# First stage: the next layer's taps ahead of the next rows, later weight package and tap store, a last turn of its own; last loop: sums one turn later

## The edit

- First stage, ScalarE and VectorE: the next pair's `a1` taps come ahead of the next rows `x`.
- GpSimd waits for the first three blocks of rows (`s_x0` at 96) before it loads package 0; package 1 and the store of the second block's forward taps (`fw1d`) move to the third turn, and the wait for that store moves behind the routing. The load of rows for a scatter is split off as `scatter_rows`, so that the last pair's comes ahead of two packages.
- The eighth turn has an order of its own: TensorE turns the pair before ahead of its first `apply`, gates and ranks it ahead of the second; the two composites of this turn are each placed half by SyncE and half by ScalarE.
- The last shared tile's sum and save are moved behind the first steps of the chosen experts' tiles.
- `SUMS`: one sum in place of two in the last loop's first turn, each later sum moved accordingly.

```diff
         ENDS = {1: 2, 3: 3, 5: 4}
-        SUMS = {0: (9, 10), 1: (11, 12), 2: (13, 14), 3: (15,)}
+        SUMS = {0: (9,), 1: (10, 11), 2: (12, 13), 3: (14, 15)}
...
-        def place_kernel(eng, c, g):
+        def place_kernel(eng, c, g, pairs=(0, 1)):
...
             hold(eng, s_a0, NG * c + g + 1)
-            for pair in range(2):
+            for pair in pairs:
                 for b in range(2):
...
             load_x(2)
-            sp.wait_ge(s_fw[1], 1)
-            sp.dma_start(fw1d, fw[1][:, :, :].rearrange("p k n -> p (k n)")).then_inc(s_fw_out, 16)
             for i in range(NB):
...
                         load_x(2 * i + 3 + u)
+                    if i == 2 and u == 1:
+                        sp.wait_ge(s_fw[1], 1)
+                        sp.dma_start(fw1d, fw[1][:, :, :].rearrange("p k n -> p (k n)")).then_inc(s_fw_out, 16)
+                    if i == NB - 1 and u == 0:
+                        place_kernel(sp, 0, 2 * i + 1, (1,))
                     keep_crow(2 * i + u)
                     if i + 1 < NB and u == 0:
-                        place_kernel(sp, 0, 2 * i + 2)
+                        place_kernel(sp, 0, 2 * i + 2, (0, 1) if i + 2 < NB else (0,))
...
                 if 0 < i < NB:
-                    place_kernel(act, 0, 2 * i + 1)
+                    place_kernel(act, 0, 2 * i + 1, (0, 1) if i < NB - 1 else (0,))
                 if n < NB:
+                    a1_high(act, n)
                     x_high(act, 0, 2 * i + 2)
-                    a1_high(act, n)
+                else:
+                    for u in range(2):
+                        xt_high_of(act, 0, 2 * i - 2 + u)
                 conv_rows(act, 0, 2 * i)
-                if i > 0:
+                if 0 < i < NB - 1:
                     for u in range(2):
...
                     a0_high(act, 0, 2 * n)
+                    if n == NB - 1:
+                        place_kernel(act, 0, 2 * n, (1,))
                     x_high(act, 0, 2 * i + 3)
+                else:
+                    gate_tanh(i - 1)
                 conv_rows(act, 0, 2 * i + 1)
-                if i > 0:
+                if 0 < i < NB - 1:
                     gate_tanh(i - 1)
...
                         x_tile_of(h + 1, 0)
-                save(n - 1, 1, ytok, 2 * n - 1)
...
                 silu(h0, 0)
+                save(h0 - 1, 1, ytok, NG - 1)
                 with act.Fori(0, n - 1) as i:
...
                     bias_sums(pe, 1, 0)
+                if n == NB:
+                    pe.wait_ge(s_logit, i - 1)
+                    for u in range(2):
+                        turn_rows(pe, 0, 2 * i - 2 + u)
                 apply(pe, 0, 2 * i)
...
                     back1(pe, n)
-                if i > 1:
+                if 1 < i < NB - 1:
                     pe.wait_ge(s_logit, i - 1)
-                if i > 0:
+                if 0 < i < NB - 1:
                     for u in range(2):
...
                     back0(pe, 2 * n)
+                else:
+                    gate(i - 1)
+                    ranks(i - 2, 3, (224, 480))
                 apply(pe, 0, 2 * i + 1)
...
                     bias_sums(pe, 1, 2)
-                if i > 0:
+                if 0 < i < NB - 1:
                     gate(i - 1)
...
                     back0(pe, 2 * n + 1)
-                if i > 1:
+                if 1 < i < NB - 1:
                     ranks(i - 2, 3, (224, 480))
...
                 if n < NB:
+                    a1_low(dve, n)
                     x_low(dve, 0, 2 * i + 2)
-                    a1_low(dve, n)
                 if i == 0:
...
                         part()
-                rows_and_x(n - 1, 1)
...
                 xt_low(h0, 1)
+                rows_and_x(h0 - 1, 1)
                 gated(h0, 0)
...
+            pool.wait_ge(s_x0, 96)
             load_pack(0)
-            load_pack(1)
             pool.wait_ge(s_edges, 1)
...
             pool.wait_ge(s_squared, 2)
-            pool.wait_ge(s_fw_out, 16)
             pool.wait_ge(s_k3[1], 1)
...
-            def scatters(i):
+            def scatter_rows(i):
                 for u in range(2):
...
                     pool.dma_start(prow[:, u, :], xtok[g * P:(g + 1) * P, :]).then_inc(s_pool_in[u], 16)
+
+            def scatters(i):
                 hold(pool, s_slots, i + 2)
...
                         early_piece(2 * i + u)
+                if i == 2:
+                    load_pack(1)
                 if i > 1:
+                    scatter_rows(i - 2)
                     scatters(i - 2)
             for i in (NB - 3, NB - 2):
+                scatter_rows(i)
                 scatters(i)
+            scatter_rows(NB - 1)
             pool.wait_ge(s_conv[0], NG)
...
             pool.wait_ge(s_route, 1)
+            pool.wait_ge(s_fw_out, 16)
             for m in range(EARLY_PACKS, 4):
```

## What the kernel has to compute

```python
out = _layer(out, style, weights[i], biases[i], mod_w[i], mod_b[i], typ)  # same, upsample, same, downsample
...
# first block, after its convolution
scores = jax.nn.sigmoid(x @ gate_w.T) + bias
topk_w, topk_idx = jax.lax.top_k(scores, TOPK)
...
z = jax.nn.silu(g) * u
zw = z * cw.T[:, :, None]
out = jnp.einsum('eti,ehi->th', zw, Wd)
out = out + jax.nn.silu(x @ Sg.T) * (x @ Su.T) @ Sd.T
```

## Baseline

| | |
|---|---|
| median of 3 runs | 985.79 us (984.18 to 986.06) |
| profiled execution, own time | 995.48 us |
| its span | 993.6 us |
| TensorE busy (matmul) | 889.6 us, 90% |
| VectorE busy | 458.7 us, 46% |
| ScalarE busy | 351.4 us, 35% |
| GpSimd busy | 474.5 us, 48% |
| share of TensorE in the chain that ended last | 70% |

### Profiler output for the unedited kernel

One profiled execution on the slowest core, in us unless ns is written; L12 is line 12 of the kernel. 1 busy time (PEld: TensorE's weight loads), 2 busy tenths in 40 slices (PEclk: granted clock), 3 DMA queues, 4 the chain that ended last, 5 costly groups with the idle time before them and its releaser, 6 DMA issues.

```text
span 993.6 us, 17408 instructions
## 1 busy us (share of the span) xinstructions
PE 889.6 (90%) x4998; PEld 764.7 (77%) x4999; DVE 458.7 (46%) x1348; ACT 351.4 (35%) x923; POOL 474.5 (48%) x456
## 2 busy tenths in 40 slices
PE   4978899789897999999969999999968776999997
PEld 4878899788675777777757777777768675889996
DVE  6725444434552333332312323233357844766665
ACT  2434644332221334343313333333334230324331
POOL 3414334456388772269699940000156652552431
PEclk9989998879998999999979999999999875979998
DMA  7296798968997674647667533433369687795651
GB/s 171 65 258 174 210 287 258 265 222 285 319 331 209 178 224 124 170 135 229 177 176 222 165 106 106 106 106 106 117 190 297 197 248 210 210 256 149 174 151 64
DMA packets 117441, 189.86 MB, mean 191 GB/s; under 512 B 19728, under 2 KB 59664, under 8 KB 117008
## 3 DMA queue, kind: packets, MB, share of 16 engines
q1 hardware_dynamic: 67264, 79.76, 30.4%
q0 software_dynamic: 24288, 75.81, 25.8%
q10 hardware_dynamic: 25840, 33.70, 9.7%
HBM read 108.66 MB, written 59.57 MB: 169 GB/s over the span
## 4 chain that ended last, share of the span: by engine, by line
PE 70%; DVE 11%; DMA 6%; POOL 4%; issue 3%; ACT 2%; ACTq 2%; SPq 2%; POOLq 0%; DVEq 0%
PE bank L719 52%; PE bank L729 5%; PE bank L1239 4%; DVE csum L1837 3%; PE bank L837 3%; PE bank L737 2%; DMA x_tile<-in_x 2%; PE bank L1257 2%; ACTq L401 2%; SPq L401 1%; DMA gath<-tile_y,yslot 1%; POOL pack L2002 1%; PE bank L738 1%; POOL gath L2110 1%; POOL composite L401 1%
## 5 line engine op out<-in xcount | busy, mean ns | idle before, releaser
L719 PE MATMUL bank<-pack,xT 128*128 (+1 forms) x1332 | 368.1, 417 | 15.2 <-POOL pack L2002 8.6
L719 PEld LDWEIGHTS bank<-pack,xT 128*128 128x128 f32 x1332 | 244.1, 195 | 62.1 <-issue 15.0
L719 PE MATMUL bank<-pack,zT 128*128 (+1 forms) x570 | 149.7, 398 | 6.8 <-DVE zT L1745 6.7
L1740 DVE TENSOR_TENSOR xT<-bank,xT 128x512 fp32r<-128x512 f32 x95 | 65.5, 691 | 188.9 <-ACT xT L979 188.8
L719 PE MATMUL bank<-xin,composite 128*128 128x256 f32 x960 | 132.5, 300 | 11.2 <-DMA composite<-kernels 8.7
L719 PEld LDWEIGHTS bank<-xin,composite 128*128 128x128 f32 x960 | 128.4, 211 | 13.7 <-DMA composite<-kernels 10.4
L729 PE MATMUL bank<-A,back_taps 128*128 128x224 f32 (+2 forms) x720 | 110.2, 310 | 29.3 <-DVE A L668 21.2
L719 PEld LDWEIGHTS bank<-pack,zT 128*128 128x128 f32 x570 | 104.0, 188 | 37.7 <-issue 10.3
L729 PEld LDWEIGHTS bank<-A,back_taps 128*128 128x128 f32 x720 | 102.3, 203 | 33.0 <-DVE A L668 23.4
L2051 POOL DMA_INDIRECT sorted_x<-prow,slot x64 | 63.3, 988 | 76.1 <-DVE slot L1578 42.6
L2002 POOL TENSOR_TENSOR pack<-rawp,pack 128x1552 fp32r<-128x1552 f32 (+1 forms) x28 | 92.1, 3288 | 3.2
(11 more groups left out here) (297 smaller groups left out, 1146.8 us busy)
## 6 DMA issues: line engine op xcount, KB each, us to landing
tin<-sorted_x SPq DMA_DIRECT2D x79, 256.0 KB, 3.1
tile_y<-ty ACTq DMA_DIRECT2D x79, 256.0 KB, 3.6
rawp<-in_packs POOLq DMA_DIRECT2D x53, 256.0 KB, 5.5
rawp<-in_packs POOLq DMA_DIRECT2D x12, 528.0 KB, 7.6
composite<-kernels SPq DMA_DIRECT2D x72, 80.0 KB, 2.3
raw<-in_packs POOLq DMA_DIRECT2D x20, 256.0 KB, 6.2
composite<-kernels ACTq DMA_DIRECT2D x56, 80.0 KB
xrow<-in_x SPq DMA_DIRECT2D x16, 256.0 KB
```

The source lines that it names most:

```text
L719: mm = pe.matmul(dst, lhs(p), rhs(q), start=start and k == 0, stop=stop and k == n - 1)
L1740: tt(xT[:, u, 1, :, :].rearrange("p c t -> p (c t)"), bank[6 + u][:, :], xT[:, u, 0, :, :].rearrange("p c t -> p (c t)").bitcast(F), SUB). ...
```

## Measured

Faster: a run takes 1.5% less time than it did.

The changed kernel takes 970.51 us (967.55 to 973.65, 4 runs) against 985.92 us (984.18 to 986.92) for the kernel before: a ratio of 0.9846, with a 95% interval of 0.9806 to 0.9886. The profiled execution of after took 968.44 us.

What follows compares the result with a forecast made beforehand. TensorE was taken to bound the kernel over most of its span. Gains of 6 + 2 + 4 + 9.5 - 1.5 = 20 us, less 4 us given back, left 16 us: 970 us, range 961 to 979.

Steps and rivals of the forecast that it cites:

- 8 us from the last loop: Last loop: the wait for xT nearly all goes, about 9.5 us, less 1.5 us added to waits for hwT.
- 9.5 us from that wait: Last loop: without sum 10 in the first turn, nearly all of TensorE's 10.4 us wait for xT goes.
- 1.5 us that the later turns pay for hwT: Last loop, fourth turn: one sum more ahead of its low-rank rows can add 1.5 us to waits for hwT.
- 12 us won in the first stage, 4 us given back: First stage: gains of 6, 2 and 4 us, less 4 us for package 1 and the tap store in busy turns.
- the first was forecast at 6 us: First stage, before back0: taps put first and packages later bring back about 6 us of TensorE's unnamed wait.
- The 2 us at the waits for A: First stage: the same order of taps and packages saves 2 us of the 7.5 us of waits for A.
- The last turn, forecast at 4 us: First stage's last turn: two-queue composites, earlier turned rows and gating cut waits for composites and picked, about 4 us together.
- the term for what is given back: First stage: package 1 and tap store fall into turns with DMA engines about 0.9 busy, delaying composites and rows; 4 us lost.

## Review

### Why the prediction was right in its number, and where not

The prediction was 970 us and the kernel took 970.5 us, but by another sum than the one forecast. The prediction took 8 us from the first stage (12 won, 4 given back) and 8 us from the last loop; the runs give the edits of the first stage about nothing and the last loop nearly all.

**The main cause, shown: one sum less in the last loop's first turn.** With the new table of sums as the only edit the kernel before took 972.1 us against 983.1 us, a ratio of 0.9879 (0.9822 to 0.9936); with every other edit but this one it took 982.6 us, a ratio of 1.0005 (0.9973 to 1.0036). Through the change TensorE's wait for xT, the turned rows that VectorE hands it, falls to 0.5 us; it was 10.4 us before and 12.6 us in the run without the new table. VectorE had stood 11.77 us at the sum of block 10, whose gather GpSimd issues only behind a composite's placing, and xT stood behind that sum in VectorE's program. The table alone gained 11 us and the full change 15.4 us (ratio 0.9846, 0.9806 to 0.9886); the two intervals overlap, so it is not shown that the other edits add anything to it.

**The idle time of the last loop was sized right.** The prediction counted 9.5 us from that wait less 1.5 us that the later turns pay for hwT, the turned rows of the low-rank part, 8 us in all. Measured by TensorE's idle time in the loop: 24.1 us before against 15.7 us with the new table alone (8.4 us), and 25.5 us without the table against 15.9 us with it (9.5 us). The waits for hwT rose from 4.3 to 6.0 us, by 1.7 us.

**What the sum left out there: TensorE's clock.** The prediction priced idle time alone. The same matmuls of the last loop keep TensorE busy 160.5 us without the new table and 155.2 us with it, 5.3 us less. In the trace of before, which took 995.5 us, the clock was 0.62 in the stretch that holds the wait and 0.50 for the 11 us behind it, which is the lower level, 1.2 GHz; with the full change it was 1.00 there, 2.4 GHz. The windows of before around the wait (start and end, length, busy us of PE, PEld, DVE, ACT and POOL, then clock, DMA share and GB/s):

```profile
813.00:828.64 15.64, 5.26 (x31) 5.06 (x31) 5.16 (x10) 1.86 (x7) 11.45 (x12) 0.62 0.88 285
828.64:840.00 11.36, 11.36 (x43) 10.49 (x44) 4.62 (x25) 1.24 (x5) 0.94 (x1) 0.50 0.73 195
```

and of after, at the same steps:

```profile
808.00:820.00 12.00, 11.44 (x86) 10.91 (x87) 7.07 (x32) 3.23 (x13) 9.38 (x11) 1.00 1.02 287
820.00:835.00 15.00, 12.87 (x97) 12.07 (x97) 12.41 (x42) 6.05 (x21) 9.04 (x12) 1.00 0.92 273
```

The Trainium skill (TensorE: Matmul & The Clock Gate, "HAM oscillation — how this bites in real kernels") says that a wait of TensorE can drop the array to the lower rate, so that the work behind it starts slow. The trace of before agrees with its 0.50; in the run without the new table it was 0.80 behind an even longer wait. With the new table alone, without that wait, TensorE was busy 162.4 us in the loop, longer than the 160.5 us of the run that has the wait. So the clock is a possible second part of the gain and not a shown one, and what it is worth stays open. That the total came to the forecast figure is partly luck: the edits of the first stage gave 0.5 us without the new table and not 8 us, the new table alone 11 us and not 8 us, and the remaining 4 us of the 15.4 us lie within the intervals.

**The step that failed: 12 us won in the first stage, 4 us given back.** By it the shared tiles' first product would have come 8 us earlier than before. It came at 223.1 us before and at 230.2 us after, 7 us later.

Of the gains, the first was forecast at 6 us, for the taps put first and for the packages put later. It is real: the gap ahead of back0 closed and the second apply starts 5 us earlier (62.0 us against 67.2 us). But it does so with the old order of taps and rows as well (62.4 us): the packages' later start, which lets the rows land, is enough. The 2 us at the waits for A, the taps on their way into the composite, are there in the traces (7.5 to 5.0 us), but the same waits took 10.3 us with the new table alone, where nothing in the first stage was changed, so such a difference says little. The last turn, forecast at 4 us, did roughly that: from the fourteenth apply to the shared tiles' first product it took 38.8 us before, 38.4 us with the new table alone, and 34 to 37 us in five of the six runs that have the new turn (39.7 us in the one with the package and the tap store back at the start).

What failed is that the gains would last, and the term for what is given back. From the second to the fourteenth apply it took 117 us before and 131.5 us after, some 14 us more (timeline of TensorE, before and then after):

```profile
67.18 4.70 PE L719 MATMUL bank<-xin,composite 128*128 128x256 f32 x30
...
184.30 3.88 PE L719 MATMUL bank<-xin,composite 128*128 128x256 f32 x30
```

```profile
62.04 3.78 PE L722 MATMUL bank<-xin,composite 128*128 128x256 f32 x30
...
193.54 3.78 PE L722 MATMUL bank<-xin,composite 128*128 128x256 f32 x30
```

TensorE's waits name it: up to 192 us, composites went from 3.9 to 15.1 us of waiting while those for A fell from 7.5 to 4.5 us; and behind waits of 2 us and more an apply of the full change took 5.4 to 6.4 us in place of 3.8.

With the package and the tap store moved behind the first stage, the shared tiles begin at 220.0 us. Three kernels with the first stage of the full change (the full change itself, the one without the new table, and the one with only the last shared tile's steps put back) begin them at 225.7 to 230.2 us, so by these single traces the transfers cost 6 to 10 us and not 4; and without them 3 us of the 12 won are left. The prediction had sized the 4 us for turns whose DMA engines were already 0.9 busy. In the trace of before the share was 0.69 from 92 to 110 us, where the transfers then fell, and about 0.9 only later; with them it was 1.00.

**How the early gain turned into waits for composites.** TensorE comes to the third apply sooner, but the composite for it is placed by eight DMAs of one queue, issued one after the other, and landing behind them. Twice the end of such a chain, ahead of the third and of the sixth apply, in the run with every edit but the new table (start us, us, what):

```profile
69.30 0.60 SPq L401
69.90 0.04 issue
69.95 2.14 DMA composite<-kernels
72.09 0.04 issue
72.13 5.37 PE bank L722 x30
...
94.56 1.03 ACTq L401
95.59 0.03 issue
95.62 11.25 DMA composite<-kernels
106.87 0.04 issue
106.91 5.16 PE bank L722 x28
```

The second is in the third turn, where the package and the taps load beside it: 11.25 us to land, against 2.14 us. With these two transfers moved out of the stage the stretch from the second to the fourteenth apply took 124.9 us, 5 to 7 us less than in the three kernels with the first stage of the full change; with the old order of taps and rows 129.4 us, so the order is not the cause. Most of the rest is the early start itself, which is not kept: without these transfers the second apply starts 6 us ahead of the kernel before, but the eighth at 123.1 us against 123.7 us. What sets the pace of these turns was not found. For the time it did not matter: with the new sums all of these kernels took 968 to 974 us, although the shared tiles began anywhere from 220 to 230 us. What the first stage lost, the shared tiles partly regained: the wait that ends the shared stage was 5.4 us before and 1.1 us after, and the two kernels come to the wait for the next weight package within 1 us of each other (490.97 and 491.63 us). Moving the last shared tile's sum and save was not the reason: with these two alone put back that wait was 1.8 us and the kernel took 971.3 us, while with the new table alone, the first stage as before, it was 4.0 us. In the two longer waits VectorE stood at that sum for a tile of x that landed late (5.31 and 3.86 us).

**Composites on two queues.** In the last turn the split shortens the issue, from 6.3 us for eight DMAs of SyncE to 3.3 us and 3.8 us for four each of SyncE and ScalarE, and the wait ahead of that turn's first apply went from 4.8 to 0.5 us, part of it because turned rows now fill the gap; the landing itself did not get shorter, 4.18 us before and 5.25 us after. The Trainium skill (Trainium Kernel Development and Optimization, "Key Constraints") says that DMAs of several queues run on the same 16 DMA engines and that issuing from several engines saves only the issue time. The two landings agree.

### What to carry to other kernels

A step that waits for a transfer, put ahead of work in an engine's own order that has its inputs, holds up the engines that wait for that work; here moving one such step by a turn, one line, gave 11 us, and all other edits without it nothing that shows. Where several waits of one stage are added up as gains, ask for each what the engine meets next: a gap closed ahead of a chain of placings was paid again at the next composite. And test a change of many edits by its complement: one run with the suspected edit alone and one with all but it told in one go which part moved the time.

### What the runs showed of the hardware

TensorE's granted clock behind a wait of 10 to 13 us was 0.50 for 11 us in one trace and 0.80 for 13 us in another of nearly the same loop: a wait of about the same length was followed by a different clock.

A composite's placing, 80 KB a DMA, landed 2.14 us behind its last issue in an undisturbed turn and 11.25 us where a package of four 256 KB pieces and one of 528 KB and a tap store of 1088 KB ran beside it. With the larger transfers at the start another composite was late, and the stage ended no earlier (229.6 us against 230.2 us); with them behind the stage it ended at 220.0 us.
